# High parts copied behind each gelu, and one low part moved to the next block, in a mixture-of-experts block loop

## The edit

ScalarE copies the high part of each half right behind that half's gelu. VectorE subtracts the low part of half 0 at the end of the step as before, and that of half 1 in the next step, behind the first two evacuations of transposed columns.

```diff
@@ ScalarE, step
                             act.activation(gelu[:, m, :], psH[m][:, :], ACT.Gelu, bias=b1s[:, st.par(), m:m + 1]).then_inc(f_g, 1)
-                        for m in range(KE):
                             act.wait_ge(f_g, st.front(KE, 0, m + 1))
                             act.activation(hT[:, 0, m, :], gelu[:, m, :], ACT.Copy).then_inc(f_hhi, 1)
@@ VectorE
+                    def gelu_lo(st, off, m):
+
+                        dve.wait_ge(f_hhi, st.front(KE, off, m + 1))
+                        dve.tensor_tensor(hT[:, 1, m, :], gelu[:, m, :], hT[:, 0, m, :].bitcast(F32), ALU.subtract).then_inc(f_hs, 1)
@@ VectorE, step
                         take_turned(st, 0)
                         take_turned(st, 1)
+                        if not st.first:
+                            gelu_lo(st, -1, 1)
                         dve.wait_ge(f_whi, st.front(1, 0, 1))
                         dve.tensor_tensor(w1p[:, 1, :, :], weights_of(w1_all, expert), w1p[:, 0, :, :].bitcast(F32), ALU.subtract).then_inc(f_wlo, 1)
...
                         find_tokens(bank_of(st, USE[KD]), st.block(2), st.par(), lambda per, k: st.steps(per, 2, k))
-                        for m in range(KE):
-                            dve.wait_ge(f_hhi, st.front(KE, 0, m + 1))
-                            dve.tensor_tensor(hT[:, 1, m, :], gelu[:, m, :], hT[:, 0, m, :].bitcast(F32), ALU.subtract).then_inc(f_hs, 1)
+                        gelu_lo(st, 0, 0)
```

## The computation

```python
gates = _top_k_softmax(logits, TOP_K)                    # 8 experts, 2 per row
h = jax.nn.gelu(jnp.einsum('bsd,edh->bseh', x, w1) + b1, approximate=False)   # 512 -> 256
expert_out = jnp.einsum('bseh,ehd->bsed', h, w2) + b2                         # 256 -> 512
out = jnp.einsum('bse,bsed->bsd', gates, expert_out)
...
x = x + jnp.tanh(g_ffn[0]) * _L0_ffn_ref(_layernorm(x, axis=-1), ...)
```

## Where the time went without the edit

| what | value |
|---|---|
| median of 3 runs | 2056.38 us (2055.45 to 2057.36) |
| the profiled execution: own time, span | 2054.78 us, 2052.4 us |
| TensorE busy with matmuls, share of the span | 1856.9 us, 90% |
| VectorE, ScalarE, GpSimd busy | 1448.5, 1186.4, 494.9 us |
| chain that ended last, largest shares | issue 14%, GpSimd 13% |
| granted TensorE clock, mean | 0.977 |
| L1184 gathers: count, mean of one | 152, 1190 ns |
| L1214 scatters: count, mean of one | 144, 1580 ns |
| L1388 low parts of gelu: count, mean of one | 74, 688 ns |

### One profiled run, no edit

One profiled execution on the slowest core, in us unless ns is written; L12 is line 12 of the kernel. 1 busy time (PEld: TensorE's weight loads), 2 busy tenths in 40 slices (PEclk: granted clock), 3 DMA queues, 4 the chain that ended last, 5 costly groups with the idle time before them and its releaser, 6 DMA issues. The chain is left out here.

```text
span 2052.4 us, 38515 instructions
## 1 busy us (share of the span) xinstructions
PE 1856.9 (90%) x10720; PEld 1046.9 (51%) x10721; DVE 1448.5 (71%) x3607; ACT 1186.4 (58%) x2044; POOL 494.9 (24%) x419
## 2 busy tenths in 40 slices
PE   0599999999999999999999999998389898998987
PEld 0244444444444444444444444443267777776775
DVE  6577777867767877786786877773566666666665
ACT  1066676666756757666676666665255555555554
POOL 1000000000000000000000000000257777777776
PEclk9999999999999999999999999999599999999999
DMA  3887788787877968878787796864268777877784
GB/s 105 119 149 157 131 176 153 138 166 149 160 126 149 185 134 156 171 119 167 148 162 146 127 193 95 172 137 140 75 117 157 137 146 141 156 144 130 143 143 70
DMA packets 173119, 292.06 MB, mean 142 GB/s; under 512 B 37982, under 2 KB 42078, under 8 KB 172944
## 3 DMA queue, kind: packets, MB, share of 16 engines
q1 hardware_dynamic: 140016, 222.26, 54.9%
q0 software_dynamic: 32928, 67.68, 19.0%
HBM read 127.09 MB, written 71.63 MB: 97 GB/s over the span
## 5 line engine op out<-in xcount | busy, mean ns | idle before, releaser
L948 DVE TENSOR_REDUCE mx<-bank 128x1 f32<-128x512 f32 x1024 | 686.9, 685 | 261.8 <-PE bank L735 256.4
L639 ACT ACTIVATE prob<-bank 128x512 f32<-128x512 f32 x1024 | 593.2, 595 | 418.8 <-PE bank L723 418.1
L723 PE MATMUL bank<-stB,stA 100*128 100x512 f32 x1024 | 481.1, 472 | 20.6 <-issue 20.5
L735 PE MATMUL bank<-stA,stB 98*128 98x512 f32 x1024 | 420.8, 413 | 24.6 <-DMA stA<-regrouped_then_w 20.3
L723 PEld LDWEIGHTS bank<-stB,stA 100*128 100x128 f32 x1024 | 195.3, 191 | 308.5 <-ACT prob L639 158.7
L593 POOL TENSOR_TENSOR hold<-ones 128x1 f32<-128x1 f32 x16 | 3.1, 193 | 1210.9 <-PE bank L710 1177.2
L696 PE MATMUL bank<-prob,ones 128*32 128x512 f32 x2048 | 276.4, 612 | 0.0
L696 PE MATMUL bank<-prob,vin 128*32 128x512 f32 x2048 | 272.7, 604 | 0.0
L1146 PE MATMUL bankb<-w_hi,gelu_parts 128*128 x576 | 199.2, 406 | 47.0 <-issue 40.7
L1214 POOL DMA_INDIRECT out_dram<-yout,scatter_ids x144 | 227.5, 1580 | 52.9 <-issue 52.3
L1184 POOL DMA_INDIRECT rows_in<-xn_rows,gather_ids x152 | 180.8, 1190 | 236.2 <-DVE rows_in L1395 195.1
(11 more groups left out here) (184 smaller groups left out, 2133.4 us busy)
## 6 DMA issues: line engine op xcount, KB each, us to landing
stB<-regrouped_then_w SPq DMA_DIRECT2D x192, 256.0 KB, 4.5
stA<-regrouped_then_w SPq DMA_DIRECT2D x192, 256.0 KB, 7.2
x_k_then_w<-in_x_dram SPq DMA_DIRECT2D x16, 1024.0 KB, 8.4
x_k_then_w<-in_ctx_dram SPq DMA_DIRECT2D x16, 1024.0 KB, 12.2
vin<-in_ctx_dram SPq DMA_DIRECT2D x16, 1024.0 KB, 13.5
xres<-in_x_dram SPq DMA_DIRECT2D x16, 1024.0 KB, 8.7
out_dram<-xres SPq DMA_DIRECT2D x16, 1024.0 KB, 10.1
xn_rows<-xn SPq DMA_DIRECT2D x64, 256.0 KB, 6.1
```

The costliest lines, as they stand in the source:

```text
L639: act.activation(prob[:, u % 2, j, :], psS[j % 2][:, :], ACT.Exp).then_inc(s_exp, 1)
L723: pe.matmul(psS[j % 2][:, :], stA[0:100, g, j, kt * P:(kt + 1) * P], stB[0:100, g, j, :], start=True, stop=True).then_inc(s_qk, 1)
L735: pe.matmul(psM[s % 2][:, :], stB[0:98, g, j, i * P:(i + 1) * P], stA[0:98, g, j, :], start=True, stop=True).then_inc(s_m, 1)
L948: dve.tensor_reduce(mx[:, s // 4, s % 4:s % 4 + 1], psM[s % 2][:, :], AX.X, ALU.max).then_inc(s_mx, 1)
```

## Expected

TensorE and GpSimd nearly bound the block loop; about 1.3 us from the first step and 1.09 us from each of 35 more give about 39 us, less one or two for waits: 2018 us, range 2010 to 2030.

## Measured

The edit saved 1.6% of the run time.

The changed kernel takes 2022.68 us (median of four runs, 2021.0 to 2027.23) against 2055.99 us for the kernel before (four runs as well, 2055.45 to 2057.36): a ratio of 0.984, 95% interval 0.9823 to 0.9858, or 33 us less. The profiled execution took 2023.74 us, its span is 2021.3 us.

What follows compares the result with a forecast made beforehand.

Steps and rivals of the forecast that it cites:

- half 1's low part would bring no new wait on TensorE: On TensorE: half 1's low part goes behind two evacuations, but half 0's second product and two more columns come first; no new wait.
- The way to a slower kernel that it named: On VectorE: the moved 0.65 us subtraction delays evacuations, bias additions and output by over 1.33 us; about 2060 us, slower 0.03.
- the low part of the weights, which now comes later, has the second product as cover: On VectorE: the weights' subtraction moves later, but the whole second product covers it; no new wait expected.
- the first loop step would give 1.3 us: In the block loop's first step: closing TensorE's gap ahead of half 0's second product gives about 1.3 us.
- 35 steps would save GpSimd's wait of 1.09 us each: In 35 loop steps: the gain is capped by GpSimd's wait for the gated output, 1.09 us each.
- gathers and scatters set the pace afterwards: On GpSimd: once its wait for the gated output is used up, its gathers and scatters bound the step.

## Looking back

### Why the prediction was right in the direction and nearly in the size

**The main cause.** The 33 us come from the loop's step, 15.02 us before and 14.11 us behind the change. Before, TensorE waited 1.33 us in 34 of 36 steps for half 0's low part, which stood behind half 1's gelu; behind the change this gap is 0.16 us in the mean. With the kernel before, a scatter less in every step left the step at 15.02 us: it was TensorE's wait, not GpSimd's work, that set the pace, although the chain ran through GpSimd alone.

**That half 1's low part would bring no new wait on TensorE: right, and more than a side condition.** In the changed kernel no gap stands ahead of the second pair of transposed columns or of the second product of half 1. With the copies reordered alone, and half 1's low part left at the end of the step, the kernel took 2052.28 us against 2055.26. In 18 of 36 steps TensorE's wait came back, 0.8 to 1.4 us long, as one for the evacuation of transposed columns, behind that low part on VectorE; in 18, all but two of them others, VectorE's subtractions held GpSimd up. With the low part moved alone it took 2059.87 us. Each part without the other gives next to nothing; the prediction did not say so. The way to a slower kernel that it named, the moved low part holding up evacuations and bias additions, did not come about.

**That the low part of the weights, which now comes later, has the second product as cover: right for TensorE, but it left GpSimd out.** Before, this subtraction ran beside the gathers and ended about 2 us behind the first hold. In the changed kernel it runs beside the first hold, and all 31 holds over 0.85 us end 0.03 to 0.05 us behind it.

**That the first loop step would give 1.3 us: failed.** It took 22.79 us for 22.56 on GpSimd. TensorE's gap closed in it too (0.03 us for 1.34), but the 24 matmuls of its first product took 7.06 us for 5.85: the granted clock in 1495 to 1500 us was 0.62, for 1.00 before. In both kernels it stood at 0.50, the 1.2 GHz level, while TensorE waited 17 us for the first gathered rows, and it rose later in the changed one. That the change makes it rise later is not shown: in the run that had the change, the gelu left in PSUM and the weights' subtraction replaced, it rose at 1492.9 us, as early as before the change (1493.2), and the first step took 21.49 us.

**That 35 steps would save GpSimd's wait of 1.09 us each: the term was mis-sized.** They saved 0.91 us, 32 us in all (35 x 0.91), for the 38 forecast. Of the 0.18 us, 0.06 were not there to save: 1.09 is the mean of the steps that waited, over all steps it is 1.03. Another 0.10 us of wait were left, and the rest of the step, taken as constant, grew by 0.02. That it grew so little is luck. The scatters grew by 0.42 us and the first hold by 0.34, the gathers shrank by 0.55 and the second hold's stretch by 0.19. The main reason is VectorE: a subtraction with both operands in SBUF (where all tiles but the matmuls' banks lie) holds up an instruction of GpSimd that has not begun yet. Before, the low parts of the gelu began some 0.4 us into the third scatter and cost it nothing, and that of the weights held up a gather (second gather 1.49 us in the mean, 1.05 behind the change). The change moved them to the second scatter and the first hold. With the gelu left in PSUM, in the bank that the matmul wrote, half 0's subtraction had one SBUF operand, and the second scatter went from 1.95 back to 1.58 us.

**That gathers and scatters set the pace afterwards: right that GpSimd is on the path, wrong about the mechanism.** With one scatter less a step the changed kernel took 1996.02 us, 27 us less, and TensorE was busy without a break at 13.35 us a step. So TensorE alone could have gained 1.67 us a step, not 1.33, and 0.76 of it was not had. But with the gelu in PSUM the four scatters were shorter by 0.46 us a step, and the step stayed at 14.05 us, the time at 2025.79 us. What limits the step is, as far as the trace shows it, a loop through the gathered rows and the engines behind them. In one step of the changed kernel the four gathers end at 1809.83 us; the transposes of their rows wait for the rows to land and run from 1813.70 to 1814.79; ScalarE copies from 1814.93; VectorE, which had waited 0.44 us for the copy, evacuates, makes half 1's low part and then the weights' low part, until 1818.58; the first hold ends at 1818.62 and the next four gathers at 1823.80, 13.97 us after the last ones. Not every step closes it in this way: TensorE waited for rows in 16 of 36 steps, VectorE's first evacuation waited for ScalarE's copy in 33 of 34, and in 11 of 36 the gated output came later than the gathers. The link from the weights' subtraction to the hold was tried: with that subtraction replaced by an operation with only one SBUF operand, on top of the gelu in PSUM, the hold was back at 0.77 us, the step at 13.77, the time at 2008.18 us. The other links are read from the trace alone.

### What to carry to other kernels

A chain that stays on one engine does not show that this engine sets the pace: look for its one wait, and take a piece of its work away; if the wait only grows, another engine leads. Moving an operation forward on one engine can hand the same wait to the next thing that engine, or its neighbour in program order, has to do; two moves that give next to nothing alone can give all together. A gain that is bounded by another engine's idle time assumes that this engine's work stays as long as it was; look at which of its instructions will run beside what.

### What the runs showed of the hardware

A VectorE subtraction with both operands in SBUF holds up an instruction of GpSimd that has not begun yet, and the same subtraction with one operand in PSUM does not: the second scatter's instruction on GpSimd took 1.98 us beside the first kind and 1.58 us beside the second, and GpSimd's addition of one column ahead of the gathers, 0.77 us long beside an operation with one operand in PSUM, took up to 1.58 us beside a 1.22 us subtraction of weights and ended 0.03 to 0.05 us behind it. The order counts: 36 scatters of the kernel before, into which such a subtraction began 0.37 to 0.51 us behind their start, took 1.54 to 1.57 us. The bias additions, with one operand in PSUM, left the changed kernel's gathers beside them at 1.00 to 1.05 us. The Trainium skill, "SBUF — State Buffer", section "SBUF: two separate sides", states that VectorE and GpSimd share one port pair as an exclusive lock, which a VectorE operation with two SBUF inputs holds against a GpSimd operation that reads SBUF; these traces agree for that addition, which reads SBUF; the scatter was delayed as well, by 0.40 us beside a subtraction of 0.69 us.
